# Writing out the image loop, wider key-value products, and another order for the first loads

**Trace summary.** How to read it: one execution, slowest core, us unless ns; L and a number is a source line. 1 busy time by engine, 2 the same in 40 slices (tenths; PEclk the granted TensorE clock), 3 DMA queues, 4 the chain that set the end, 5 groups by cost and what they waited for, 6 DMA issues and landing times.

```text
span 1494.8 us, 23542 instructions
## 1 busy us (share of the span) xinstructions
PE 1233.8 (83%) x7724; PEld 627.4 (42%) x7724; DVE 995.0 (67%) x1607; ACT 879.0 (59%) x1457; POOL 468.7 (31%) x623
## 2 busy tenths in 40 slices
PE   5787799797978888787987879878897899979856
PEld 4333344344434344443544434444443444434343
DVE  2665587845778477766777567784677758684561
ACT  1656577564765657565675647746575666756412
POOL 2001016510464006530174203640056301641360
PEclk9887899998999999999999999999999999999977
DMA  7242223223242223332142232412234312420111
GB/s 249 48 108 69 66 63 79 76 57 100 57 114 61 51 74 83 87 85 76 37 97 73 73 100 57 111 41 66 81 69 102 85 43 75 94 59 2 43 28 43
DMA packets 51344, 111.31 MB, mean 74 GB/s; under 512 B 15504, under 2 KB 15760, under 8 KB 50992
## 3 DMA queue, kind: packets, MB, share of 16 engines
q1 hardware_dynamic: 48576, 100.85, 27.9%
q0 software_dynamic: 2480, 8.78, 1.9%
q10 hardware_dynamic: 192, 0.26, 0.1%
HBM read 21.75 MB, written 8.39 MB: 20 GB/s over the span
## 4 chain that ended last, share of the span: by engine, by line
PE 49%; DVE 22%; issue 14%; ACT 7%; SPq 4%; DMA 2%; POOL 1%; DVEq 0%; ACTq 0%; POOLq 0%
PE ps_o L585 11%; PE ps_s L570 11%; DVE negmax L937 10%; ACT probs L805 4%; PE work L716 4%; PE work L597 4%; PE work L721 4%; PE work L609 4%; PE work L658 3%; PE work L644 3%; DVE ln_st L1002 3%; DVE tok L1013 2%; SPq L417 2%; DVE t L1087 1%; ACT t L869 1%
## 5 line engine op out<-in xcount | busy, mean ns | idle before, releaser
L937 DVE TENSOR_REDUCE negmax<-ps_s 128x1 f32<-128x1024 f32 x512 | 620.4, 1216 | 328.7 <-PE ps_s L570 327.3
L805 ACT ACTIVATE probs<-ps_s,negmax 128x1024 f32<-128x1024 f32 x512 | 569.8, 1113 | 416.7 <-DVE negmax L937 412.7
L570 PE MATMUL ps_s<-q_st,k_st 128*128 128x512 f32 x1024 | 416.3, 493 | 148.1 <-ACT probs L805 98.8
L570 PEld LDWEIGHTS ps_s<-q_st,k_st 128*128 128x128 f32 x1024 | 172.5, 197 | 396.3 <-ACT probs L805 231.7
L585 PE MATMUL ps_o<-probs,v_scaled 128*32 128x512 f32 x2048 | 271.2, 651 | 6.0 <-POOL v_scaled L1213 6.0
L1213 POOL TENSOR_TENSOR v_scaled<-v_tok,rsums 128x128 f32<-128x128 f32 x128 | 51.6, 403 | 652.4 <-DVE rsums L943 651.3
L597 PE MATMUL work<-xg,w_qkv 128*128 128x512 f32 x256 | 121.3, 597 | 2.0 <-DVE t L1087 2.0
L585 PEld LDWEIGHTS ps_o<-probs,v_scaled 128*32 128x32 f32 x2048 | 56.8, 116 | 148.6 <-issue 135.2
L658 PE MATMUL work<-ln_ch,w_qk 128*128 128x512 f32 x232 | 110.8, 600 | 8.0 <-DVE k_ch L1113 8.0
L1272 POOL TENSOR_TENSOR x<-x,csum 128x1024 f32<-128x1024 f32 x45 | 106.5, 2368 | 3.2
L805 ACT ACTIVATION_READ_ACCUMULATOR probs<-ps_s,negmax 128x1 f32 x512 | 99.6, 194 | 0.0
(11 more groups left out here) (143 smaller groups left out, 1362.1 us busy)
## 6 DMA issues: line engine op xcount, KB each, us to landing
q_st<-hi SPq DMA_DIRECT2D x124, 128.0 KB, 2.4
q_st<-lo SPq DMA_DIRECT2D x124, 128.0 KB, 2.4
k_st<-hi SPq DMA_DIRECT2D x240, 64.0 KB, 2.0
k_st<-lo SPq DMA_DIRECT2D x240, 64.0 KB, 2.0
x<-in_x SPq DMA_DIRECT2D x8, 1024.0 KB, 4.9
out_x<-ln_ch SPq DMA_DIRECT2D x16, 512.0 KB, 3.5
xg<-in_x POOLq DMA_DIRECT2D x7, 1024.0 KB, 6.1
t<-shared SPq DMA_DIRECT2D x64, 64.0 KB, 2.3
```

The lines of the kernel that those rows point to most:

```text
L570: mm = pe.matmul(ps_s[s % 2][:, half * HALF:half * HALF + HALF], k_st[:, h, j * P:j * P + P], q_st[g][:, h, half * HALF:half * HALF + HALF ...
L805: act.activation(probs[:, j % 2, h, :], ps_s[s % 2][:, :], ACT.Exp, bias=negmax[:, s % 4:s % 4 + 1], accum_out=sums[:, j % 2, h:h + 1]).th ...
L937: dve.tensor_reduce(negmax[:, s % 4:s % 4 + 1], ps_s[s % 2][:, :], AX_X, ALU.max, negate=True)\
```

**Starting point.**

- median of 3 runs: 1504.45 us (1497.1 to 1507.12)
- profiled execution, own time: 1496.43 us
- its span: 1494.8 us
- TensorE busy: 1233.8 us, 83%
- VectorE busy: 995.0 us, 67%
- ScalarE busy: 879.0 us, 59%
- GpSimd busy: 468.7 us, 31%
- mean granted TensorE clock: 0.938
- GpSimd addition 128x512 (L453), mean: 1.280 us, 28 times
- instruction queue (q8): 77 packets, 1.26 MB

**Task.**

```python
x = _L0_conv_ref(x, ...)                       # group norm, qkv, softmax over keys, projection, residual
t = _to_tokens(x)
t = t + _L1_attn_ref(_ln_t(t), ...)            # linear attention, below
t = t + _L1_ffn_ref(_ln_t(t), ...)
...
k_r = _rope(kh).transpose(0, 2, 1, 3)          # k*cos + turned(k)*sin
kv  = jnp.einsum('bhnd,bhne->bhde', k_r * scale, vh * scale)
out = jnp.einsum('bhnd,bhde->bhne', q_r, kv) * z[..., None]
```

**Patch.** The loop over images 1 to 6 is written out. The key-value product adds the straight and the turned keys first, on GpSimd (`kadd`, a new entry of its slot tables), and then multiplies all four heads at once, 128 columns; the mask that was spread over heads then also removes the products between heads. In the prologue the constants and parameters are loaded ahead of the first image, warm-up and group means wait for them alone and not for the weights, ScalarE normalises the first half of the channels without waiting for the weights, the first tiles come as keys, queries, keys, values, and the stacking takes keys of the first half first and then queries, head by head. `claim` follows the new order, and `lo_done` and `hi_done` are counted by `nth_split`.

```diff
 POOL_POST = {
+    "kadd": (24, 27, 31, 32), ...
 POOL_TAIL = {
+    "kadd": (23, 23, 39, 41), ...
+FIRST_TILES = [("gn", 0), ("pk0", 0), ("pq0", 0), ("pq0", 1), ("pk0", 1), ("pv0", 0), ("pv0", 1)]
+LISTS = {"prologue": FIRST_TILES, "first": claimed(FOLD_AT, PE_NEAR, PE_AHEAD),
...
             body("first", 0, False, True)
-            with eng.Fori(1, B - 1) as i:
+            for i in range(1, B - 1):
                 body("steady", i, True, True)
...
             def prologue():                                   # SyncE
+                for dst, src in ((con[:, 0:EARLY], consts[:, 0:EARLY]), (par[:, :], params)):
+                    sp.dma_start(dst, src).then_inc(const_in, DMA)
                 for c in range(NC):
                     sp.dma_start(xg[:, c, :], x_v[0][:, c]).then_inc(x_first[c], DMA)
-                for dst, src in ((con[:, 0:EARLY], consts[:, 0:EARLY]), (par[:, :], params),
-                                 (w_qkv[:, :, :], wqkv_t)):
-                    sp.dma_start(dst, src).then_inc(early_in, DMA)
+                sp.dma_start(w_qkv[:, :, :], wqkv_t).then_inc(early_in, DMA)
...
+                stack_first_k(sp, [(h, row) for h in range(3) for row in (0, 1)], first_stacked)
                 stack_first_q(sp, (0, 1), first_stacked)
-                stack_first_k(sp, ((0, 0), (0, 1), (1, 0), (1, 1), (3, 0), (3, 1)), first_stacked)
                 stack_k(sp, 0, 0, 1)
...
                 elif name == "kv":                            # TensorE
                     pe.wait_ge(krot_done, 4 * b + 2 * n + 2)
-                    for r in range(2):
-                        for nb in range(NB):
-                            for h in range(HG):
-                                mm = pe.matmul(ps[D * h:D * h + D, 0:D],
-                                               rot_tok[:, r, nb, D * h:D * h + D],
-                                               tok[:, nb, P * n + D * h:P * n + D * h + D],
-                                               start=(r == 0 and nb == 0), stop=(r == 1 and nb == NB - 1))
+                    for nb in range(NB):
+                        mm = pe.matmul(ps[:, 0:P], rot_tok[:, 0, nb, :], tok[:, nb, P * n:P * n + P],
+                                       start=(nb == 0), stop=(nb == NB - 1))
                     mm.then_inc(made[name], 1)
...
             def prologue():                                   # TensorE
-                pe.wait_ge(early_in, EARLY_LOADS)
+                pe.wait_ge(const_in, CONST_LOADS)
                 warm_up(8)
-                pe.wait_ge(weights_ready, 1)
-                for tile in claimed(PE_AHEAD):
+                for tile in FIRST_TILES:
                     pre_tile("prologue", -1, tile)
                     if tile[0] == "gn":
-                        warm_up(18)
+                        warm_up(20)
+                        pe.wait_ge(weights_ready, 1)
                 scores(0, 0)
...
                 elif name == "kv":                            # VectorE
-                    dve.tensor_tensor(kv_c[:, n, :].rearrange("p (h d) -> p h d", h=HG),
-                                      ps[:, 0:D].rearrange("p (o d) -> p o d", o=1).to_broadcast([P, HG, D]),
-                                      const("head_mask").rearrange("p (h d) -> p h d", h=HG), ALU.mult)\
-                       .then_inc(kvc_done, 1)
+                    dve.tensor_tensor(kv_c[:, n, :], ps[:, 0:P], const("head_mask"), ALU.mult).then_inc(kvc_done, 1)
...
+            def turned_keys(b, n):                            # GpSimd
+                rows = slice(4 * (n % 2), 4 * (n % 2) + 4)
+                pool.wait_ge(krot_step, 4 * b + n + 1)
+                pool.tensor_tensor(rot_tok[:, 0, rows, :], rot_tok[:, 0, rows, :], rot_tok[:, 1, rows, :], ALU.add)\
+                    .then_inc(krot_done, 1)
```

More of the change, by code:

```diff
@@ L91 @@
 POOL_POST = {
-    "rsqrt1": (11, 12, 13, 14), "rsqrt2": (38, 42, 44, 45), "kmean": (29,),
+    "kadd": (24, 27, 31, 32), "rsqrt1": (11, 12, 13, 14), "rsqrt2": (38, 42, 44, 45), "kmean": (29,),
     "lepe": (15, 16, 17, 20, 20, 21, 22, 23, 25, 25, 26, 28), "turn": (28, 30, 35, 36, 36, 37),
@@ L117 @@
 POOL_TAIL = {
-    "rsqrt1": (3, 4, 10, 10), "rsqrt2": (45, 46, 48, 48), "kmean": (37,), "lepe": (10, 10, 12, 13, 20, 28),
+    "kadd": (23, 23, 39, 41), "rsqrt1": (3, 4, 10, 10), "rsqrt2": (45, 46, 48, 48), "kmean": (37,), "lepe": (10, 10, 12, 13, 20, 28),
     "turn": (38, 39, 40, 41, 41, 44), "pairs": (48, 48, 48, 49),
@@ L155 @@
 BANK = banks()
-LISTS = {"prologue": claimed(PE_AHEAD), "first": claimed(FOLD_AT, PE_NEAR, PE_AHEAD),
+FIRST_TILES = [("gn", 0), ("pk0", 0), ("pq0", 0), ("pq0", 1), ("pk0", 1), ("pv0", 0), ("pv0", 1)]
+LISTS = {"prologue": FIRST_TILES, "first": claimed(FOLD_AT, PE_NEAR, PE_AHEAD),
          "steady": claimed(PE_POST, PE_NEAR, PE_AHEAD), "last": claimed(PE_POST, PE_NEAR), "epilogue": claimed(PE_TAIL)}
-BEFORE = {"first": "prologue", "steady": "steady", "last": "steady", "epilogue": "last"}
 BANK[("w1", 0)], BANK[("w1", 1)] = 0, 1
@@ L168, with tile_before @@
     EPILOGUE_BANK[_tile] = EPILOGUE_BANK[("fc2", 0)]
-def tile_before(kind, tile):
+def tile_before(kind, i, tile):
     here = LISTS[kind]
@@ L179, in tile_before, with nth_split @@
         return None, 0
[L180 to L186, removed]
+    earlier = {"first": "prologue", "steady": "first" if i == 1 else "steady", "last": "steady", "epilogue": "last"}[kind]
+    return [t for t in LISTS[earlier] if BANK[t] == number[tile]][-1], 1
+SPLIT = [("pq0", 0), ("pq0", 1), ("pk0", 0), ("pk0", 1), ("pq1", 0), ("pq1", 1), ("pk1", 0), ("pk1", 1)]
+def nth_split(b, tile):
+    if b == 0 and tile in SPLIT[0:4]:
+        return [t for t in FIRST_TILES if t in SPLIT].index(tile)
+    return SPLIT.index(tile)
 AHEAD = {"gn": 1, "pq0": 1, "pk0": 1, "pv0": 1, "pq1": 0, "pk1": 0, "pv1": 0}
@@ L288, in param @@
             return par[:, a:b] if n is None else par[:, a + n:a + n + 1]
+        const_in = sem("const_in")
         early_in = sem("early_in")
@@ L306, in build @@
         first_stacked = [sem(f"first_stacked{h}") for h in range(HG)]
+        first_stacked_act = sem("first_stacked_act")
         first_stacked_pool = [sem(f"first_stacked_pool{h}") for h in range(HG)]
@@ L331, in build @@
         kmean_done = sem("kmean_done")
+        krot_step = sem("krot_step")
         krot_done = sem("krot_done")
@@ L356, in build @@
         out_done = sem("out_done")
-        EARLY_LOADS, LATE_LOADS = 3 * DMA, 5 * DMA
-        FIRST = (6, 6, 4, 2)
+        CONST_LOADS, EARLY_LOADS, LATE_LOADS = 2 * DMA, DMA, 5 * DMA
         LACK = 16 * DMA
@@ L373, in build @@
             "qk": (elu_done, 8, lambda n: 1 + n),
-            "kT": (krot_done, 4, lambda n: 1 + n), "kv": (kvc_done, 2, lambda n: 1 + n),
+            "kT": (krot_step, 4, lambda n: 1 + n), "kv": (kvc_done, 2, lambda n: 1 + n),
             "den": (den_copied, 1, lambda n: 1), "denT": (den_done, 1, lambda n: 1),
@@ L386, in first_k @@
             return isinstance(b, int) and (b, g) == (0, 0)
-        def first_c1(b, c):
-            return isinstance(b, int) and (b, c) == (0, 1)
         def load_image(eng, b):
@@ L412, in stack_k @@
                 eng.wait_ge(scores_ready, done_units)
+            else:
+                eng.wait_ge(lo_done, 4)
             cols = slice(half * HALF, half * HALF + HALF)
@@ L418, in stack_k @@
                                  part[D * h:D * h + D, cols].bitcast(F32)).then_inc(signal, DMA)
[L420 to L426, removed]
         def stack_first_k(eng, pieces, signals):
-            eng.wait_ge(lo_done, 4)
+            eng.wait_ge(lo_done, 1 + nth_split(0, ("pk0", 0)))
             for h, row in pieces:
@@ L434, in stack_first_k, with stack_first_q @@
                              part[D * h:D * h + D, 0:HALF].bitcast(F32)).then_inc(signals[h], DMA)
+        def stack_first_q(eng, rows, signals):
+            eng.wait_ge(lo_done, 1 + nth_split(0, ("pq0", 1)))
+            for h in range(HG):
+                for row in rows:
+                    part = (hi, hi, lo, lo)[row]
+                    eng.dma_start(q_st[0][D * row:D * row + D, h, :].bitcast(F32),
+                                 part[D * h:D * h + D, :].bitcast(F32)).then_inc(signals[h], DMA)
         def turn_q(eng, b, n):
@@ L546, in claim @@
             def claim(kind, i, tile):
-                before, earlier = tile_before(kind, tile)
+                before, earlier = tile_before(kind, i, tile)
                 if before is None:
@@ L551, in claim @@
                 signal, per_image, after = READ[before[0]]
-                pe.wait_ge(signal, per_image * image_of(i - earlier, before) + after(before[1]))
+                b = image_of(i - earlier, before)
+                here = 1 + nth_split(b, before) if before in SPLIT else after(before[1])
+                pe.wait_ge(signal, per_image * b + here)
             def scores(i, s):
@@ L558, in scores @@
                     if j == 0:
```

(37 more changed lines are left out.)

**Outcome.** The edit saved 2.5% of the run time.

The kernel takes 1464.95 us (median of 4 runs, 1460.74 to 1466.6) where the kernel before took 1503.31 us (4 runs, 1497.1 to 1507.12). The ratio is 0.9745, 95% interval 0.9707 to 0.9783: faster by 2.6%.

A forecast was written before the change was run, and what follows sets the result against it. TensorE was taken to bound the seven overlapped images. 1504 - 27 (loop) - 10 (start) + 9 (products and additions) = 1476 us, stated as 1472 us because the additions may hide better, range 1450 to 1494 us.

The forecast's parts named there:

- the loop's gain: Looped images: writing the loop out removes three TensorE pauses, 8.5 us an image, of which 4.5 us return, 27 us in all.
- the products' cost: Key-value products: wider products and GpSimd additions cost 1 us an image and 2 us in the tail, 9 us together.
- the start's gain: Prologue: constants first, keys stacked before queries and queries head by head bring scores forward, 10 us gained.
- TensorE's pauses belong to the jump: Looped images: pauses of 3.99, 2.50 and 2.04 us are instruction fetching at the jump and behind a burst.
- The third pause, behind the burst: After each looped image's second key-value burst: 3.99 us of TensorE idle, read as instruction fetching, removed by writing the loop out.
- That discount: Looped images: maxima and exponentials fill part of the pauses, so 4.5 of 8.5 us an image return.
- Constants first: Prologue: loading constants first brings the group means some 2.5 us forward.
- first scores at 27 us: Prologue: stacking keys before queries, and queries head by head, lets scores start near 27 us instead of 36.61 us.
- The tail: End of the kernel: the products and GpSimd additions cost 2 us there, part of the 9 us.

**Why the prediction was right in its direction and its time, and wrong in three of its terms.**

The main cause is TensorE's own loop. With the loop written out for TensorE alone the kernel took 1454.21 us, ratio 0.9695; with it written out for the four other engines alone 1505.31 us, ratio 1.0055. The forecast said 1472 us, 1450 to 1494, faster; the kernel took 1464.95 us against 1503.31 us before. That the sum came so near is luck in part: the loop's gain and the products' cost were taken too small, the start's gain too large, and these met.

**That TensorE's pauses belong to the jump: right.** The forecast read three pauses an image, of 3.99, 2.50 and 2.04 us, as the fetching of instructions at the jump and behind a burst of 128 narrow products. The two at the image's border stand behind the scores of an image's first unit, where a pass of TensorE's loop ends. At all 15 borders where TensorE jumps back (five each in the kernel before, with the wide products alone and with the others' loops alone written out) it stood 2.5 to 5.1 us ahead of the second unit's scores, and up to 2.04 us more among the value projections; in six of the 15 the view names ScalarE for the first of these. Neither pause is there at the entry into the loop, where nothing jumps back, nor where TensorE's loop is written out. This fits what the Trainium skill says in "Runtime: NRT & Kernel Launch", section "Instruction fetch mechanics": instructions are fetched ahead in sequence only, and a taken branch out of the pages at hand makes the engine wait for a fetch. The trace agrees by the place of the pauses and by the instruction queue: with narrow products it carried 77 packets where TensorE jumps and 62 where it doesn't, with wide ones 64 and 48, and the others' loops changed nothing in it. That the pause is the fetch itself no record shows.

**The third pause, behind the burst: right that it goes, but what its going gives can be lost again behind it.** In each of the six looped images TensorE stood 3.5 to 4.1 us behind the second burst. With the loop written out and the bursts kept it stopped at a burst, for nothing that the view names, three times in all, 7.1 us in sum. With wide products in the kept loop the pause was gone as well, so burst and jump together made it. There the stretch around it, from an image's 33rd to its 37th exponential, fell from 81.6 to 71.4 us over the six images, and the images still took no less: from there to the 53rd exponential they took 309.9 us in place of 298.3 us. Ahead of the feed-forward products (45th to 49th exponential) and at the first of them (49th to 53rd) the granted clock was 0.85 and 0.91 in five of six images, where before it was 0.85 in four and then 1.00 in all. Why it fell no run tells.

**The size of the loop's term: 27 us were forecast, 38.6 us came with the loop written out and nothing else.** That run took 1459.98 us, and the kernel before 1498.54 us beside it. The forecast took 4.5 of 8.5 us an image, since maxima and exponentials would fill the rest. That discount failed, and the border's two pauses come at five jumps, not in six images. At the border nothing fills the pauses: five borders went from 66.9 to 36.6 us in sum with the whole change, 6.1 us each, more than the 4.3 to 4.9 us of the two pauses, since behind them the granted clock fell to 0.77 and 0.88 in three of five, where it was 1.00 in all five after. Another 13.8 us came from the rest of images 1 to 6, and 11.9 of them from the stretch around the second product, 81.6 us before and 69.7 us after. This, too, goes mostly with TensorE's loop: with that loop alone written out the stretch took 61.3 us and the whole rest 964.2 us, before 976.8 us; with the others' loops written out 83.5 and 987.2 us. The clock takes part: in the image of the kernel after that took 3.5 us longer than its neighbours, the granted clock was 0.81 and 0.90 around the feed-forward products where the image two before it had 1.00.

**The start: 10 us were forecast, 2.3 us came.** Two steps failed. Constants first were to bring the group means 2.5 us forward; they came 1.65 us forward (10.49 us, before 12.14 us), since the image then lands later (its statistics start at 6.93 us, before at 4.23 us), and the second warm-up held TensorE until the first projection at 16.91 us, as before. And first scores at 27 us were to carry the whole start; they came at 31.39 us, the first exponential 5.7 us earlier than before, but the second unit's scores waited 3.32 us for its queries, behind them stood the same 32 value projections (4.62 us), and from the third unit on 2.1 to 2.3 us were left. With the second warm-up halved the first scores started 2.0 us earlier still, though its group means were 0.9 us ahead from loads that landed sooner, and the end didn't move. The 2.3 us themselves are uncertain: the first image ended at 184.4 to 187.8 us in the five traces with the old start and at 181.4 to 184.1 us in the three with the new one.

**The products and additions: 9 us were forecast, about 14.5 us came.** In the middle images the wide products cost little on balance. Around the second product the written-out kernel took 11.6 us with them, at a granted clock of 0.85; with narrow ones it took 9.0 to 10.1 us at 1.00 in the nine of twelve images that show no long stop there. Most of that came back behind it: the rest of an image took 159.9 us with wide products in five of six, and with narrow ones 157.5 to 160.6 us in eight of those nine. The last image took 3.9 us more, lost from its second product on. The tail was mis-sized, 2 us for what measured 10.6 us: the forecast priced the additions (1.28 us each) and not the order. GpSimd takes its work in order, waited 7.34 us for VectorE's turned keys at one addition, and the query rotation behind it, which doesn't need those keys, waited too: it ended 65.1 us behind the last exponential, before 53.6 us. With the last image's product put back to narrow products without additions the tail fell from 114.6 to 103.4 us and the kernel took 1453.7 us.

**What to carry to other kernels.**

Look for idle time of the engine that bounds the kernel which ends on nothing, and compare a pass of a hardware loop with a pass that is written out: if the pauses stand at the same place in each pass and not in the other, write the loop out, for that engine alone if program size matters. Price such a pause by the stretch behind it as well, since the clock may fall there, and by what else is waiting: two pauses of some 4.6 us cost 6.1 us, and when one of 3.99 us went by itself, 10.2 us came back around it over six images and 11.6 us went again behind it, at a lower clock. Work moved to an engine that runs in order costs what stands behind it: price the wait at its head, not its length.

**What the runs showed of the hardware.**

- A jump of TensorE's loop cost 4.6 us where the granted clock stayed at 1.00 (borders of 11.89 and 12.00 us against 7.32 us) and up to 7.7 us where part of the border ran at 1.2 GHz (14.98 us, 0.77). Jumps of the four other engines cost nothing that shows: with TensorE's loop alone written out four of five borders took 7.2 to 7.5 us.
- Straight code can pause too: in a written-out burst of 128 narrow products TensorE stopped for 4.47 us before the last one. The section of the Trainium skill named above calls the crossing from one block of instructions to the next mostly hidden; in this burst the measurement differs, if that is what the pause is.
- Ten warm-up products fewer let the first projections start some 2 us earlier (2.9 us, 0.9 of them from loads that landed sooner), but they took 9.12 us at a granted clock of 0.79 where they had taken 7.21 us at 1.00.
